# Rows of expert layer 2 gathered by an inverse routing, convolution weights prepared in the embedding, the taps' rest added by VectorE

## Chip, core and metric

One core of a Trainium2 chip runs the whole program, launched once. The engines of the core run beside each other and meet at semaphores: TensorE (PE in the profile; PEld is its loading of stationary weights), VectorE (DVE), ScalarE (ACT), GpSimd (POOL) and SyncE (SP, which here only issues DMAs). The metric is the device time of one execution in microseconds, the median over runs.

## What is computed

The input is 64 images of 3 x 96 x 96. Five stages follow each other on T = 64 x 36 = 2304 tokens of D = 192 values, with a layer norm after each of the last four:

```python
h = tok(x)                                # patches of 16x16 of the image and 4 shifts, layer norm, projection
h = ln(h + dynamic_convolution(h))        # 12 heads, 9 taps, weights of the taps by softmax per token
h = ln(h + experts_with_shared(h))        # 8 experts, top 2, hidden 512, gated, and one shared expert
h = ln(h + attention(h))                  # 12 heads of 64, per image
h = ln(h + (h' + experts(h')))            # second layer; h' = h, own norm, 8 experts, top 2, hidden 768
```

What the second expert layer computes, with `tokens` its normed input:

```python
logits = tokens @ router_w
probs = jax.nn.softmax(logits, axis=-1)
topw, topi = jax.lax.top_k(probs, TOP_K)
topw = topw / jnp.sum(topw, axis=-1, keepdims=True)
gates = gates.at[jnp.arange(T)[:, None], topi].set(topw)
h = jax.nn.silu(jnp.einsum('td,edf->etf', tokens, w1))
y = jnp.einsum('etf,efd->etd', h, w2)
out = jnp.einsum('te,etd->td', gates, y)
return residual + out
```

And the last step of the convolution, for each of the K = 9 taps k: `out += v[l + k - 4] * w[l, :, k]`, where w is a softmax over the nine taps for each token and head.

## The kernel before

Tokens lie in NT = 18 tiles of 128 partitions. The stages run one behind the other; in each, every engine has its own program, in the order in which it is written, and waits on semaphores. A matrix product in full precision is made from 16-bit halves: each operand is split into a high part (by ScalarE) and a low part (the rest, by VectorE or GpSimd), and `five` (L82) issues five products.

**Embedding** (`patch_embedding`, L154). Per tile t: TensorE turns the tile (`turn_x`), ScalarE and VectorE split it (`split_x`, L246 and L325), TensorE projects it, VectorE folds in the mean (`fold`) and counts the statistics of a later tile (`count`). VectorE's order is the loop from L363. GpSimd adds the bias and makes low parts of groups of three tiles. x is held in six buffers.

**Convolution** (`dynamic_convolution`, L605). At its start SP loads the stage's weights (L639 to L643) and then clears the row slots of the next stage in HBM (`clear_slots`, L804). GpSimd sets six padding edges to zero (L656 to L661) and adds two halves into xb (L663 to L667). ScalarE and VectorE split the weights (L686, L708 to L712), then VectorE adds xa (L717) and runs nine multiply-adds on it. In the taps (from L750) VectorE makes `prod[k % 2]`, TensorE adds tiles 0 to 13 of it into PSUM (L800; an identity product), and GpSimd adds tiles 14 to 17 into h (L680; TS = 14). Product k waits until both have used product k-2.

**Experts** (`experts`, L811; called twice, as f0 with a shared expert and as f1 without). The router gives two experts for each token. A row's place is its rank in its expert's list; each list is padded to blocks of 128 rows, at most NB = 43 blocks. The rank is counted with two products against a triangle and against ones (L1135, L1136), and VectorE works out `pos` (L1070) in some thirty small steps. Then GpSimd scatters the rows, their gate and their number into `slots` in HBM with 36 indirect DMAs (L931); SP loads block after block from there into R = 6 buffers xb (L896, L897). For each block, `pipelined` (L123) gives each engine its order. TensorE in step i: turn the rows of block i+3 (L1181), first products of block i+2 (L84 to L88), turn of the hidden values of block i+1 (L1174), second products of block i (L1163). VectorE: low part of the turned rows of block i+3 (L1085), low hidden part of i+1 (L1099), result of block i times its gate into `ys` (L1109). GpSimd sends each result by an indirect DMA to `sums` (L937), and SP reloads the buffer when that send has landed (`reload`, L908). Weights of all experts are split into 16 bits before the first block in f1: ScalarE's half L950 and L951, VectorE's L1012 to L1014; SP holds two buffers of weights and loads expert e when expert e-2 is split (L889). TensorE starts the blocks when all are split and the rows of the first have landed. At the end the rows of `sums` come back (L918).

**Attention** (`attention`, L1259). Its SP program loads sums and then clears the slots once more for f1 (L1385).

The pipeline's loop, in the form that the change extends:

```python
for i in range(-lead, 0):
    peeled(i)
with eng.Fori(0, (n - lead) // r) as q:
    for u in range(r):
        for a, f in stages:
            f(r * q + u + a, (u + a) % r, q + (u + a) // r)
```

## Time and profile before

| | us |
|---|---|
| median of 3 runs | 1297.62 (1295.67 to 1299.86) |
| the profiled execution, its own time | 1293.82 |
| its span | 1292.1 |
| TensorE, VectorE, ScalarE, GpSimd busy in the span | 910.4, 801.6, 569.1, 513.2 |
| mean granted TensorE clock, as a share of full speed | 0.835 |

Where the stages lie in the span: embedding to 101.9, convolution to 238.6, norm and expert layer 1 up to about 560, attention to 980, expert layer 2 to 1276, last norm to the end.

How to read the rows below: in the timeline a row is start and duration in us, engine, line of the kernel, operation, tile written <- tiles read, shape, count; the bracket is the idle time of the engine just before, and what ended it. Durations of a merged row (x8) are sums. In the windows a row is a stretch of the span, its length, then busy time and count for PE, PEld, DVE, ACT and POOL, the granted TensorE clock, the busy share of the 16 DMA engines, and GB/s. No single row bounds the program; each stage has to be read by itself.

### The profile page before, as it was taken

What the parts mean: (1) busy time and instruction counts of PE and PEld (TensorE: products, weight loads), DVE (VectorE), ACT (ScalarE), POOL (GpSimd) and SP (SyncE); (2) the same over time, 40 slices, a digit from 0 to 9 for tenths busy, and PEclk for the clock granted to TensorE, in tenths of its full rate; (3) what the DMA queues carried; (4) which work ended last, traced back from release to release, by engine and by line L of the source; (5) the groups of instructions that cost most, each with busy time, mean ns of one, the idle gap of its engine ahead of it and who ended that gap; (6) DMA issues with size and microseconds to landing.
All of it is one profiled execution on the core that took longest, in us unless ns stands there. A gap on an engine that the chain in (4) does not pass through costs nothing. (4 is left out here: it accounts for less than half of the span.)

```text
span 1292.1 us, 25358 instructions
## 1 busy us (share of the span) xinstructions
PE 910.4 (70%) x8625; PEld 651.9 (50%) x8626; DVE 801.6 (62%) x1389; ACT 569.1 (44%) x1030; POOL 513.2 (40%) x495
## 2 busy tenths in 40 slices
PE   7875639348879999914688888887961009999980
PEld 6872225235545666613355555556751006777760
DVE  6967867676744444755278888889863533333335
ACT  2462210235533333415477777775554214444430
POOL 0133127527202222336455566654783661222221
PEclk9995559759989999957588889998795558999995
DMA  8406000215653222136000000000003531222215
GB/s 238 139 16 147 13 1 0 91 55 169 220 184 90 58 57 57 49 116 132 1 2 2 2 2 2 2 2 2 2 1 130 207 126 43 55 52 54 54 41 168
DMA packets 61641, 89.85 MB, mean 70 GB/s; under 512 B 19037, under 2 KB 53313, under 8 KB 59129
## 3 DMA queue, kind: packets, MB, share of 16 engines
q1 hardware_dynamic: 53696, 73.11, 19.6%
q0 software_dynamic: 7584, 15.62, 3.4%
q8 instruction: 53, 0.87, 0.3%
q14 instruction: 27, 0.22, 0.1%
q10 hardware_dynamic: 281, 0.04, 0.0%
HBM read 60.65 MB, written 27.69 MB: 68 GB/s over the span
## 5 line engine op out<-in xcount | busy, mean ns | idle before, releaser
L937 POOL DMA_INDIRECT sums<-f_ys,f_xb x86 | 85.1, 989 | 333.5 <-DVE f_ys L1109 313.7
L1099 DVE TENSOR_TENSOR f_gl<-f_pt,f_gh 128x512 f16<-128x512 f32 (+1 forms) x104 | 82.8, 796 | 117.5 <-ACT f_gh L987 117.5
L1163 PE MATMUL f_py<-f_w,f_gh 128*128 (+1 forms) x1004 | 118.8, 247 | 6.6 <-DVE h L1104 4.7
L931 POOL DMA_INDIRECT slots<-f_xr,f_pos x72 | 78.3, 1087 | 63.2 <-DVEq L1071 41.9
L1093 DVE SCALAR_TENSOR_TENSOR f_g<-f_ph,f_act 128x512 f32<-128x512 f32 x61 | 42.0, 689 | 91.1 <-ACT f_act L976 91.1
L1163 PEld LDWEIGHTS f_py<-f_w,f_gh 128*128 128x128 f16 x1004 | 88.2, 98 | 10.1 <-DVE f_gl L1099 4.9
L1695 POOL TENSOR_TENSOR at_qsl<-at_qs,at_qsh 128x864 f16<-128x864 f32 x32 | 58.3, 1822 | 79.4 <-ACT at_qsh L1525 62.1
L976 ACT ACTIVATE f_act<-f_ph 128x512 f32<-128x512 f32 x61 | 36.4, 597 | 119.4 <-PE f_ph L88 119.1
L1174 PE MATMUL f_pt<-ident,f_g 128*128 128x128 f32 x502 | 72.1, 273 | 12.1 <-DVE f_gl L1099 12.1
L987 ACT ACTIVATE f_gh<-f_pt 128x512 f16<-128x512 f32 (+1 forms) x104 | 71.3, 686 | 13.2 <-PE f_pt L1174 13.2
L1174 PEld LDWEIGHTS f_pt<-ident,f_g 128*128 128x128 f32 x502 | 60.6, 141 | 29.9 <-DVE f_g L1093 14.2
L1699 POOL TENSOR_TENSOR at_sm<-at_sm,at_rs 72x864 f32<-72x864 f32 x32 | 56.9, 1779 | 41.6 <-DVE at_rs L1623 41.6
L1181 PE MATMUL f_px<-ident,f_xb 128*128 128x128 f32 x86 | 24.4, 283 | 67.9 <-DMA f_xb<-slots 65.9
L1691 POOL TENSOR_TENSOR at_ss<-at_ss,at_sq 128x288 f32<-128x288 f32 x80 | 64.0, 801 | 17.3 <-ACT at_sq L1507 9.1
L84 PE MATMUL f_ph<-f_w,f_xsh 128*128 x172 | 62.4, 363 | 10.3 <-issue 6.9
L968 ACT ACTIVATE f_xsh<-f_px 128x256 f16<-128x256 f32 x86 | 33.0, 384 | 81.6 <-PE f_px L1182 81.6
L85 PE MATMUL f_ph<-f_w,f_xsl 128*128 x172 | 61.8, 359 | 0.0
L86 PE MATMUL f_ph<-f_w,f_xsh 128*128 x172 | 61.8, 359 | 0.0
L87 PE MATMUL f_ph<-f_w,f_xsh 128*128 x172 | 61.7, 359 | 0.0
L88 PE MATMUL f_ph<-f_w,f_xsl 128*128 x172 | 61.6, 358 | 0.0
L1163 PE MATMUL f_py<-f_w,f_gl 128*128 (+1 forms) x502 | 58.8, 247 | 0.0
L800 PE MATMUL dc_banks<-dc_prod,ident 128*128 128x384 f32 x126 | 43.9, 506 | 19.4 <-DVE dc_prod L754 19.4
(390 smaller groups left out, 2887.2 us busy)
## 6 DMA issues: line engine op xcount, KB each, us to landing
room<-in_f_w SPq DMA_DIRECT2D x9, 1408.0 KB, 7.1
room<-in_f_w SPq DMA_DIRECT2D x8, 1344.0 KB, 7.2
pp_x<-in_x SPq DMA_DIRECT2D x18, 480.0 KB, 3.5
f_xb<-slots SPq DMA_DIRECT2D x86, 96.0 KB, 1.9
slots<-fill SPq DMA_DIRECT2D x10, 679.0 KB, 13.7
f_xr<-sums SPq DMA_DIRECT2D x4, 1152.0 KB, 7.1
pp_wl<-in_tok_w SPq DMA_DIRECT2D x5, 720.0 KB, 14.7
f_xb<-slots SPq DMA_DIRECT2D x86, 33.0 KB, 1.9
```

Of the source, the lines that this page charges most:

```text
L84: nc.tensor.matmul(out, xh[:, 0], ah, start=start, stop=False)
L85: nc.tensor.matmul(out, xl[:, 0], ah, start=False, stop=False)
L86: nc.tensor.matmul(out, xh[:, 0], al, start=False, stop=False)
L87: nc.tensor.matmul(out, xh[:, 1], b, start=False, stop=False)
L88: return nc.tensor.matmul(out, xl[:, 1], b, start=False, stop=True)
L931: nc.gpsimd.indirect_dma_start(out=slots, out_offset=bass.IndirectOffsetOnAxis(ap=pos[:, a, t:t + 1], axis=0), in_=xr[:, a, t, :], in_offs ...
L937: nc.gpsimd.indirect_dma_start(out=sums, out_offset=bass.IndirectOffsetOnAxis(ap=xb[u][:, ROW + DB - 1:ROW + DB].bitcast(I32), axis=0), in ...
L987: nc.scalar.activation(gh[:, u % 2], pt[:].rearrange("p (m q) -> p m q", m=nm), ACT.Copy).then_inc(gh_done, 1)
L1099: TT(gl[:, u % 2], pt[:].rearrange("p (m q) -> p m q", m=nm), gh[:, u % 2], ALU.subtract).then_inc(gl_done, 1)
L1163: ins = nc.tensor.matmul(py[:, 0:D], a[:, v, k, :], w[:, e, o + k * D:o + (k + 1) * D], start=(j == 0 and k == 0), stop=(j == 2 and k == n ...
L1174: ins = nc.tensor.transpose(pt[:, k * P:(k + 1) * P], g[v][:, k * P:(k + 1) * P], ident[:])
L1691: nc.gpsimd.tensor_tensor(to, to, sq[k % NM - 1][:], ALU.add).then_inc(sq_used, 1)
```

## The change

Five edits.

1. The convolution's weights and its zero edges become a `ConvolutionInputs` object. SP loads the weights in the embedding, behind the load of x tile 6; GpSimd sets the edges before its first wait; ScalarE converts in step 9 of the embedding's loop, VectorE in step 10. The start of the convolution has neither.
2. In the taps VectorE adds tiles 14 to 17 itself (`add_rest`), that of product k-1 behind product k. GpSimd has no part in them.
3. f1 scatters no rows. SP writes the 192 values of each token twice (once for each of its two experts) into `table` in HBM at the layer's start; the row ends (the last 64 values again, gate and number; 66 values) follow once the gates are known. From `pos` VectorE and GpSimd make 0/1 and numbered matrices by block and by place in the block, and TensorE multiplies them (36 products of 86 columns), which gives for each place of each block the row of the table that belongs there. GpSimd gathers each block from the table with an indirect DMA: in step i it sends block i and then gathers block i+5. Every expert has at least one block now (the first constant is -1). Empty places point to spare rows, which are cleared in the convolution (`clear_table`), and attention clears no slots.
4. f1 has four buffers for weights in place of two (two lie in the place of experts 4 to 7). Experts 1 to 7 are split in VectorE's first eight steps of the block loop, 4 to 7 in ScalarE's too; TensorE waits for expert n before block n. The first six steps of the loop are written out for this (`head`).
5. Router before splits: in f1 VectorE and ScalarE run the routing before the first split.

```diff
+def unrolled(n, r, *stages):
+
+    for i in range(-max(a for a, _ in stages), n):
+        for a, f in stages:
+            if 0 <= i + a < n:
+                f(i + a, (i + a) % r, (i + a) // r)
...
+    def sync(self, sp):
+        dr = self.dr
+        sp.dma_start(self.wst[:], dr["dc_w"]).then_inc(self.w_in, 16)
+        sp.dma_start(self.ptb[:], rows(dr["dc_ptb"], 1)).then_inc(self.w_in, 16)
+        sp.dma_start(self.wdw[:], dr["dc_dw"]).then_inc(self.bias_in, 16)
+        sp.dma_start(self.wpb[:], dr["dc_pwb"]).then_inc(self.bias_in, 16)
+        sp.dma_start(self.akb[:], rows(dr["dc_akb"], P)).then_inc(self.bias_in, 16)
+
+    def gpsimd(self):
+        for edge in (self.xa[:, 0:PAD, :], self.xa[:, NT + PAD:NTP, :], self.xb[:, 0:PAD, :], self.xb[:, HT + PAD:HTP, :],
+                     self.v[:, 0:PAD, :], self.v[:, NT + PAD:NTP, :]):
+            self.nc.gpsimd.memset(edge, 0.0)
+
+    def scalar(self, act):
+        act.wait_ge(self.w_in, 32)
+        self.nc.scalar.activation(self.wh[:], self.wst[:], ACT.Copy, scale=WS)
+        self.nc.scalar.activation(self.pth[:], self.ptb[:], ACT.Copy, scale=WS).then_inc(self.w_hi, 1)
+
+    def vector(self, dve):
+        nc, at = self.nc, 2 * P + 2 * HA * K + D
+        dve.wait_ge(self.w_hi, 1)
+        nc.vector.scalar_tensor_tensor(self.ptl[:], self.ptb[:], WS, self.pth[:], ALU.mult, ALU.subtract)
+        nc.vector.scalar_tensor_tensor(self.wl[:], self.wst[:], WS, self.wh[:], ALU.mult, ALU.subtract).then_inc(self.w_lo, 1)
+        dve.wait_ge(self.w_lo, 1)
+        nc.vector.tensor_copy(self.wh[DB:P, at:], self.wl[DB:P, at:])
+        dve.wait_ge(self.bias_in, 48)
...
+                if t == R:
+                    cv.sync(sp)
...
+                if i == HT + 1:
+                    cv.vector(dve)
...
-            for k in range(K):
-                pool.wait_ge(prod_done, k + 1)
-                if k:
-                    pool.wait_ge(prod_used, k)
-                nc.gpsimd.tensor_tensor(h[:, TS:], h[:, TS:], prod[k % 2][:, TS:], ALU.add).then_inc(prod_used, 1)
...
-            dve.wait_ge(bias_in, 64)
-            dve.wait_ge(w_hi, 1)
-            ch.link(nc.vector.scalar_tensor_tensor(wl[:], wst[:], WS, wh[:], ALU.mult, ALU.subtract))
-
-            ch.link(nc.vector.tensor_scalar(pth[:], ptb[:], WS, None, ALU.mult))
-            nc.vector.scalar_tensor_tensor(ptl[:], ptb[:], WS, pth[:], ALU.mult, ALU.subtract)
-            nc.vector.tensor_copy(wh[DB:P, O_PT + D:], wl[DB:P, O_PT + D:]).then_inc(w_ready, 1)
-
-
-            dve.wait_ge(edges, 1)
...
+            def add_rest(k):
+                dve.wait_ge(prod_done, k + 1)
+                if k:
+                    dve.wait_ge(prod_used, k)
+                nc.vector.tensor_tensor(h[:, TS:], h[:, TS:], prod[k % 2][:, TS:], ALU.add).then_inc(prod_used, 1)
...
+            add_rest(K - 1)
...
+        if not shared:
+            wst += [w[:, e:e + 2].rearrange("p e c -> p (e c)")[:, 0:2 * (2 * nw + n2)].bitcast(F32) for e in (6, 4)]
+        buffer_of = lambda e: (e % 2, e // 2) if shared else (e, 0) if e < 4 else (e % 2, e // 2 - 1)
...
             load_weights(sp, 0)
+            if not shared:
+                for a in range(2):
+                    sp.dma_start(table_rows[:, :, a, 0:D], x[:]).then_inc(table_in, 16)
             load_weights(sp, 1)
...
+                load_weights(sp, 2)
+                load_weights(sp, 3)
+                sp.wait_ge(rows_copied, 1)
+                sp.wait_ge(rows_marked, 1)
+                sp.wait_ge(routed, 1)
+                for a in range(2):
+                    sp.dma_start(table_rows[:, :, a, D:D + ROW - P], xr[:, a]).then_inc(table_in, 16)
+                for e, done in ((4, 1), (5, 2), (6, 5), (7, 6)):
+                    sp.wait_ge(w_split, done)
+                    load_weights(sp, e)
...
+                nc.gpsimd.tensor_copy(xr[:, 1, :, 0:DB], x[:, :, P:D]).then_inc(rows_marked, 1)
+                nc.gpsimd.iota(codes_i[:], pattern=[[1, 2]], base=1, channel_multiplier=2).then_inc(iotas_set, 1)
+                nc.gpsimd.iota(tiles_i[:], pattern=[[1, NT]], base=0, channel_multiplier=0).then_inc(iotas_set, 1)
+                nc.gpsimd.iota(none_i[:], pattern=[[0, QB], [P, RING]], base=2 * T + 1, channel_multiplier=1).then_inc(iotas_set, 1)
+                pool.wait_ge(iotas_set, 3)
+                nc.gpsimd.tensor_copy(codes[:], codes_i[:]).then_inc(codes_set, 1)
+                nc.gpsimd.tensor_copy(tiles[:], tiles_i[:]).then_inc(codes_set, 1)
+                nc.gpsimd.tensor_copy(none[:], none_i[:].rearrange("p a b -> p (a b)")).then_inc(codes_set, 1)
+                pool.wait_ge(consts_in, 16)
+                nc.gpsimd.tensor_copy(counted[:], consts[:, E + NT:]).then_inc(counted_set, 1)
+
+                pool.wait_ge(codes_set, 3)
+                pool.wait_ge(mask_set, 1)
                 for a in range(2):
-                    nc.gpsimd.indirect_dma_start(out=slots, out_offset=bass.IndirectOffsetOnAxis(ap=pos[:, a, t:t + 1], axis=0),
-                                                 in_=xr[:, a, t, :], in_offset=None).then_inc(scattered, 16)
+                    nc.gpsimd.tensor_tensor(right[:, a, :, 0, :], right[:, a, :, 0, :],
+                                            tiles[:].rearrange("p (t a) -> p t a", a=1).to_broadcast([P, NT, NB]), ALU.mult).then_inc(right_set, 1)
+                pool.wait_ge(table_in, 64)
+                pool.wait_ge(placed, 1)
...
+            def gather(n, u, q):
+                if q:
+                    pool.wait_ge(y_sent[u], 16 * q)
+                nc.gpsimd.indirect_dma_start(out=xb[u][:], out_offset=None, in_=table,
+                                             in_offset=bass.IndirectOffsetOnAxis(ap=place[:, n:n + 1], axis=0)).then_inc(x_in[u], 16)
+
+            if shared:
+                pipelined(pool, NB, R, (0, send))
+            else:
+                unrolled(NB, R, (0, send), (R - 1, gather))
...
+            def split_expert(e):
+                b, i = buffer_of(e)
+                act.wait_ge(w_in[b], 16 * (i + 1))
+                if e >= 4:
+                    act.wait_ge(w_split, 4)
+                nc.scalar.activation(w[:, e, 0:2 * nw], wst[b][:, 0:2 * nw], ACT.Copy, scale=WS)
+                nc.scalar.activation(w[:, e, O_2H:O_2L], wst[b][:, 2 * nw:], ACT.Copy, scale=WS).then_inc(w_hi, 1)
+
+            def next_expert(n, u, q):
+                if type(n) is int and 4 <= n + 1 < E:
+                    split_expert(n + 1)
...
+                where = pos[:].rearrange("p a t -> p (a t)")
+                nc.vector.tensor_scalar(pos_i[:, 0], where, 7, None, ALU.arith_shift_right)
+                ch.link(nc.vector.tensor_scalar(pos_i[:, 1], where, P - 1, None, ALU.bitwise_and))
+                ch.link(nc.vector.tensor_copy(pos_f[:], pos_i[:]))
+                spread = lambda a, n: a.rearrange("p (t a) -> p t a", a=1).to_broadcast([P, a.shape[1], n])
+                repeat = lambda a, n: a.rearrange("p (a q) -> p a q", a=1).to_broadcast([P, n, a.shape[1]])
+                dve.wait_ge(counted_set, 1)
+                ch.link(TT(right[:, :, :, 0, :].rearrange("p a t n -> p (a t) n"), repeat(counted[:, 0:NB], 2 * NT), spread(pos_f[:, 0], NB), ALU.is_equal))
+                dve.wait_ge(codes_set, 3)
+                for a in range(2):
+                    ins = nc.vector.tensor_scalar(right[:, a, :, 1, :], right[:, a, :, 0, :], codes[:, a:a + 1], None, ALU.mult)
+                ins.then_inc(mask_set, 1)
+                for a in range(2):
+                    for b in range(2):
+                        t = slice(b * HT, (b + 1) * HT)
+                        TT(left[:, a, t, :], repeat(counted[:, NB:], HT), spread(pos_f[:, 1, a * NT:(a + 1) * NT][:, t], P), ALU.is_equal).then_inc(left_set, 1)
...
+                dve.wait_ge(found_done, 1)
+                ch.link(nc.vector.tensor_copy(found[:], py[:, 0:2 * NB].rearrange("p (k n) -> p k n", k=2)))
+                ch.link(nc.vector.scalar_tensor_tensor(empty[:], found[:, 1], 0.0, none[:, 0:NB], ALU.is_equal, ALU.mult))
+                ch.link(nc.vector.scalar_tensor_tensor(found[:, 0], found[:, 0], 2.0 * P, found[:, 1], ALU.mult, ALU.add))
+                ch.link(nc.vector.scalar_tensor_tensor(found[:, 0], found[:, 0], -1.0, empty[:], ALU.add, ALU.add))
+                nc.vector.tensor_copy(place[:], found[:, 0]).then_inc(placed, 1)
+                split_expert(0)
...
+                pipelined(dve, NB, R, (3, rows_lo), (1, hidden_lo_of(NS)), (0, share), (3, next_expert), head=1)
...
+                pe.wait_ge(mask_set, 1)
+                pe.wait_ge(right_set, 2)
+                for a in range(2):
+                    for t in range(NT):
+                        if t % HT == 0:
+                            pe.wait_ge(left_set, 2 * a + t // HT + 1)
+                        ins = nc.tensor.matmul(py[:, 0:2 * NB], left[:, a, t, :], right[:, a, t, :, :], start=(a == t == 0), stop=(a == 1 and t == NT - 1))
+                ins.then_inc(found_done, 1)
...
+                    if not shared:
+                        pe.wait_ge(w_split, n + 1 if type(n) is int and n < E else E)
...
-                pe.wait_ge(x_in[u], 32 * (q + 1))
+                pe.wait_ge(x_in[u], (32 if shared else 16) * (q + 1))
...
+            pipelined(pe, NB, R, (3, rows_in), (2, first_of(NS, sorted_rows, by_block)), (1, turn_of(NS)), (0, second_of(NS, by_block)), head=1 - shared)
...
-            clear_slots(sp, slots, fill, filled)
-            sp.wait_ge(filled, 16 * RING)
...
-    d["consts"] = np.concatenate([np.arange(E, 0, -1), P * np.arange(NT), np.arange(NB)]).astype(np.float32)
+    d["consts"] = np.concatenate([np.arange(E, 0, -1), [-1], P * np.arange(1, NT), np.arange(NB), np.arange(P)]).astype(np.float32)
```

## Rows read from the trace of the kernel before

**Rows 1.** Windows: embedding, 70 to 80 us, columns as told above.

```profile
70.00:80.00 10.00, 9.23 (x108) 8.80 (x107) 9.67 (x28) 6.26 (x12) 2.84 (x4) 1.00 0.01 2
```

**Rows 2.** Timeline: start of the convolution, GpSimd and VectorE.

```profile
101.93 0.52 POOL L656 MEMSET dc_xa<- 128x512 f32 x1 [6.10 <-POOLq L159]
...
105.29 3.32 POOL L663 TENSOR_TENSOR dc_xb<-xx 64x1664 f32<-64x1664 f16 x1
...
106.34 3.10 DVE L708 SCALAR_TENSOR_TENSOR dc_wl<-dc_wst,dc_wh 128x784 f16<-128x784 f32 x1 [7.33 <-DMA dc_ptb<-in_dc_ptb]
...
108.68 3.94 POOL L664 TENSOR_TENSOR dc_xb<-xx 64x1664 f32<-64x1664 f16 x1
...
114.31 2.56 DVE L717 TENSOR_TENSOR dc_xa<-xx 128x2304 f32<-128x2304 f16 x1
...
117.57 1.42 DVE L723 TENSOR_SCALAR dc_ca<-dc_xa,dc_wdw 128x2304 f32<-128x2304 f32 x1
```

**Rows 3.** Timeline: three moments of the taps.

```profile
195.35 4.36 DVE L754 TENSOR_TENSOR dc_prod<-dc_v,dc_kern 128x3456 f32<-128x3456 f32 x1 [2.88 <-PE dc_banks L800]
...
210.58 3.76 DVE L754 TENSOR_TENSOR dc_prod<-dc_v,dc_kern 128x3456 f32<-128x3456 f32 x1 [1.70 <-POOL h L680]
...
225.31 4.78 PE L800 MATMUL dc_banks<-dc_prod,ident 128*128 128x384 f32 x14 [0.68 <-DVE dc_prod L754]
```

**Rows 4.** Timeline: expert layer 2 from the router to the first block.

```profile
986.21 0.17 PE L88 MATMUL f_ph<-f_rh,xx 128*128 128x8 f16 x1
...
994.25 0.30 DVE L1022 TENSOR_SCALAR f_lg<-f_ph 128x144 f32<-128x144 f32 x1
...
1006.78 0.17 DVE L1070 CAST f_pos<-f_m 128x18 int32<-128x18 f32 x1
...
1060.44 0.96 POOL L931 DMA_INDIRECT slots<-f_xr,f_pos x1 [0.30 <-issue]
...
1065.39 0.45 PE L1181 MATMUL f_px<-ident,f_xb 128*128 128x128 f32 x1 [63.79 <-DMA f_xb<-slots]
```

**Rows 5.** Timeline: block loop of expert layer 2.

```profile
1080.19 0.33 PE L84 MATMUL f_ph<-f_w,f_xsh 128*128 x1 [0.39 <-issue]
...
1234.64 0.27 PE L1181 MATMUL f_px<-ident,f_xb 128*128 128x128 f32 x1
...
1239.29 0.41 DVE L1109 TENSOR_SCALAR f_ys<-f_py,f_xb 128x192 f32<-128x192 f32 x1
...
1240.49 0.96 POOL L937 DMA_INDIRECT sums<-f_ys,f_xb x1 [3.04 <-DVE f_ys L1109]
...
1243.05 0.27 PE L1181 MATMUL f_px<-ident,f_xb 128*128 128x128 f32 x1
...
1247.56 0.34 PE L84 MATMUL f_ph<-f_w,f_xsh 128*128 x1 [0.15 <-issue]
```

**Rows 6.** Timeline: one expert's split, ScalarE and VectorE.

```profile
1019.01 1.48 ACT L950 ACTIVATE f_w<-room 128x1536 f16<-128x1536 f32 x1 [15.60 <-DMA room<-in_f_w]
...
1021.58 0.96 DVE L1012 SCALAR_TENSOR_TENSOR f_w<-room,f_w 128x768 f16<-128x768 f32 x1 [6.71 <-ACT f_w L951]
...
1023.52 1.36 DVE L1014 SCALAR_TENSOR_TENSOR f_w<-room,f_w 128x1152 f16<-128x1152 f32 x1
```

**Rows 7.** Windows: loads of weights (986), writes of slots (114).

```profile
114.00:118.00 4.00, 3.66 (x20) 2.07 (x21) 3.86 (x5) 0.66 (x2) 0.22 (x1) 0.50 1.17 219
986.00:991.00 5.00, 0.37 (x15) 0.28 (x11) 0.00 (x0) 2.54 (x2) 0.00 (x0) 0.50 0.82 348
```

**Rows 8.** Page: DMA queue of SP (packets, MB, share); landing of weights.

```profile
q1 hardware_dynamic: 53696, 73.11, 19.6%
...
room<-in_f_w SPq DMA_DIRECT2D x8, 1344.0 KB, 7.2
```

**Rows 9.** Source views of L931 (scatters) and L937 (sends): issue to landing.

```profile
DMA to landing us min/median/max: 2.4/3.1/8.1
DMA to landing us min/median/max: 2.3/2.3/6.3
```

More of the change, by code:

```diff
@@ L602, in _, with dynamic_convolution @@
                     ins.then_inc(t_done, 1)
-def dynamic_convolution(nc, dr, h, xh, xl, ident, ones16, slots, fill):
+def dynamic_convolution(nc, cv, h, xh, xl, ident, ones16, slots, table, fill):
     ctx = ExitStack()
@@ L808, in clear_slots, with clear_table, experts @@
                      fill[:, u:u + 1, :].to_broadcast([P, len(range(u, NB, RING)), ROW])).then_inc(filled, 16)
-def experts(nc, dr, x, h, xh, xl, idents, slots, sums, tag, hid, gated, shared, room, prepare=None, regroup=None, later=None):
+def clear_table(sp, table, fill, filled):
+    spare = table[2 * T:2 * T + RING * P, :].rearrange("(b p) c -> p b c", p=P)
+    sp.dma_start(spare[:, :, 0:D], fill[:, :, 0:D]).then_inc(filled, 16)
+    sp.dma_start(spare[:, :, D:D + ROW - P], fill[:, :, P:ROW]).then_inc(filled, 16)
+def experts(nc, dr, x, h, xh, xl, idents, slots, table, sums, tag, hid, gated, shared, room, prepare=None, regroup=None, later=None):
     ident, tri, ones16 = idents
@@ L851, in experts @@
         ys = [sb(f"ys{u}", [P, D]) for u in range(R)]
-        w_in = [sem(f"w_in{u}") for u in range(2)]
+        w_in = [sem(f"w_in{u}") for u in range(len(wst))]
         (w_split, w_hi, r_in, r_hi, r_ready, l_done, l_out, link, centred, exp_done, both_done, rank_done, consts_in) = (
@@ L888, in _ @@
                 first_loads(sp)
-            for e in range(2, ne):
-                sp.wait_ge(w_split, e - 1)
-                load_weights(sp, e)
-            sp.wait_ge(scattered, 16 * 2 * NT)
+            if shared:
+                for e in range(2, ne):
+                    sp.wait_ge(w_split, e - 1)
+                    load_weights(sp, e)
+                sp.wait_ge(scattered, 16 * 2 * NT)
+            else:
+                load_weights(sp, 2)
[7 more added lines that the diff above has]
+                    sp.wait_ge(w_split, done)
+                    load_weights(sp, e)
             def load(n, u, q):
@@ L897, in load @@
                 sp.dma_start(xb[u][:, D:D + ROW - P], slots[at, P:ROW]).then_inc(x_in[u], 16)
-            for n in range(R):
-                load(n, n, 0)
+            if shared:
+                for n in range(R):
+                    load(n, n, 0)
             if regroup is not None:
@@ L1051, in _ @@
             for a, mk in ((0, m1), (1, m2)):
-                nc.vector.scalar_tensor_tensor(xr[:, a, :, D], mk[:], 1.0 / WS, rd[:], ALU.mult, ALU.mult)
+                ins = nc.vector.scalar_tensor_tensor(xr[:, a, :, D if shared else DB], mk[:], 1.0 / WS, rd[:], ALU.mult, ALU.mult)
+            if not shared:
+                ins.then_inc(routed, 1)
             dve.wait_ge(rank_done, 1)
@@ L1076, in _ @@
             nc.vector.tensor_copy(eb[:], ebf[:]).then_inc(table_done, 1)
-            dve.wait_ge(rows_copied, 1)
-            if not shared:
-                for e in range(1, ne):
-                    split_weights(e % 2, e // 2)
+            if shared:
+                dve.wait_ge(rows_copied, 1)
+            else:
+                dve.wait_ge(found_done, 1)
[5 more added lines that the diff above has]
+                split_expert(0)
             def rows_lo(n, u, q):
@@ L1256, in hooks, with attention @@
         return {"sync": sync, "scalar": hi, "vector": lo}
-def attention(nc, dr, h, h2, xx, ident, ident16, slots, sums, fill, w):
+def attention(nc, dr, h, h2, xx, ident, ident16, sums, w):
     ctx = ExitStack()
@@ L1763, in build @@
         h2 = stack.enter_context(nc.sbuf_tensor("h2", [P, NT, D], F32))
-        attention(nc, dr, h, h2, xx, ident, ident16, slots, sums, fill, at_w)
+        attention(nc, dr, h, h2, xx, ident, ident16, sums, at_w)
         recycle_semaphores(nc)
-        experts(nc, dr, h2, h, xh, xl, idents, slots, sums, "f1_", HID1, False, 0, room)
+        experts(nc, dr, h2, h, xh, xl, idents, slots, table, sums, "f1_", HID1, False, 0, room)
         normalise(nc, h, h, "n5_", out=out.rearrange("t p d -> p t d"))
```

176 lines of the change are left out of this document (111 added, 65 removed).

## Prediction

> **What bounds the kernel now.** The time is a chain of stages, each with its own limit, so I read first the timeline of each stage that the change touches, engine by engine, and in each row the bracket that says what ended the idle time before it. In the embedding VectorE is busy 9.67 of 10 us, TensorE 9.23 and ScalarE 6.26 [rows 1]: VectorE sets the pace. At the start of the convolution VectorE and GpSimd take turns: a subtraction of 784 columns takes 3.10 us, and it ends 0.83 us after GpSimd's addition, which began before it, has ended (105.29 + 3.32 = 108.61, then 109.44) [rows 2]. In the taps VectorE's product (3.76 us) waits 1.70 us each time for GpSimd's addition, while TensorE needs 4.78 us for its sums [rows 3]. In expert layer 2, the routing is known at 1006.95, but the first row block is turned at 1065.39: 36 scatters, the last at 1060.44, and their landing stand between [rows 4]. After that TensorE bounds the 43 blocks: from block 3 (1080.19) to block 42 (1247.56) it is 167.4 / 39 = 4.29 us a block [rows 5].
>
> **Embedding.** VectorE gets three instructions more. The subtraction of 784 columns is priced by the one of 768, 0.96 us [rows 6], so 0.97; the other two, 192 columns on few partitions, cost at most 0.41 each by a 192-column one [rows 5]. VectorE has no room [rows 1], so nearly all of it lengthens the stage: I take +1.5 us, bounds +1.0 and +3.2 (one collision with GpSimd of 1.4 added). ScalarE's two conversions go into its free time, 3.7 of 10 us [rows 1]. The five loads (0.42 MB) go out behind the first x tiles, ahead of all that wait for a free buffer; I take them as hidden, and as +1.2 us (at 348 GB/s [rows 7]) if the first loads are what the stage waits for. The memsets only write, and come before GpSimd's first wait.
>
> **Start of the convolution.** Now the first multiplication of the convolution starts at 117.57, 15.6 us after the stage's first instruction (101.93). Afterwards neither memsets nor weights stand before it. What is left: GpSimd's four additions for xb (3.3, 3.1 alone, and two in the 1.7 us up to 114.31: 8.1 us) and VectorE's sum for xa with its two copies (114.31 to 117.57: 3.3 us) [rows 2]. As both run from the first moment and exclude each other, they add up: 11.4 us. The start is then 101.93 + 11.4 = 113.3, or 4.2 us earlier; with the +1.5 of the embedding the net is **-2.7 us**. Bounds: if they ran side by side, 12.3 us earlier, net -10.8; if nothing is won, +1.5. I take the exclusion, since the 3.10 us of the subtraction can't be had otherwise. The Trainium skill ("SBUF — State Buffer", on contention) says that a VectorE instruction with two inputs in SBUF and a GpSimd one that reads SBUF hold one port pair as an exclusive lock for a whole instruction. The trace agrees.
>
> **Taps.** GpSimd's addition of 768 columns goes to VectorE. At 3.76 us for 3456 columns it costs 0.84 there. The first products stay bound by TensorE: product 2 starts at 195.35 when TensorE frees the buffer [rows 3], products 3 and 4 each one TensorE sum later, about 4.6 us (4.78 with its latency): 199.9 and 204.6. From there the pace is VectorE's 3.76 + 0.84 = 4.6, not 5.46: product 8 starts at 204.6 + 4 x 4.6 = 223.0. Before, it starts three taps of 5.46 behind product 5 (210.58), at 226.96 [rows 3]. That is **-4.0 us**; with TensorE's 4.78 as the pace, -3.2; with 4.5, -4.4. GpSimd no longer runs here, so no lock.
>
> **Expert layer 2, until the first block.** The routing needs no weights now: it starts when TensorE's router products end, 986.4, not at 994.25 behind the first split, and takes 12.7 us to the positions: 999.1 [rows 4]. Behind it VectorE gets 1548 and 2 x 774 columns (3.3 us), four comparisons of 1152 (4.9 us), all at 1.07 ns a column by rows 6 and 3, beside two GpSimd products of 774 (1.7 us each by rows 3, in turns with the comparisons), then TensorE's last nine products and five small steps (2.4 us): the places are there at about 1014. It is late next to the **table**. All on one SP queue, in this order: weights 0 (1.38 MB), the rows twice (3.54 MB), weights 1 to 3 (4.13 MB), and the row ends (4608 packets of 264 B). Loads run at 348 GB/s, writes of 776 B rows at 219 [rows 7]: 4.0 + 16.2 + 11.9 us. For the ends: at that write rate by bytes 5.6 us, by packets (57 ns each per queue engine) 16.3 us. The page's hardware queue has 53696 packets of 1361 B in 19.6% of 16 engines' span, 75 ns each [rows 8]; the line through 57 and 75 ns gives 41 ns at 264 B, so 11.7 us. From 982.5 this ends at **1026.3** (1012 if everything ran at 348 GB/s, when the places would bind; 1031 by packets). A gather is then issued and lands; a send lands after 2.3 us, a scatter after 3.1 in the median [rows 9]. I take 2.45, nearer to the send, as both have one clear queue. First turn at 1028.9, against 1065.39: -36.5 us.
>
> **The first eight blocks.** They now share VectorE with the splits, 3.3 us each (1021.58 to 1024.88) [rows 6]. Block n needs weights n (each expert now has at least one block). Counted from VectorE's part of block 0, splits 1 and 2 end at 3.3 and 7.1; split 3 stands behind the first hidden part (whose chain is products at the low clock, Silu, transposes and copy): 13.6; split 4 waits for ScalarE's half (2.6 us [rows 6]): 19.6; split 5: 24.6; weights 6 may be loaded only after split 4, land 6 us later (7.2 in the median, often two at once [rows 8]), then ScalarE, so 32.3; split 7: 37.3. Block 7's products start at 38.9, that is 1028.9 + 1.5 + 38.9 = 1069.3. Before: 1080.19 + 4 x 4.29 = 1097.4. So **-28.1 us** of the 36.5 are left.
>
> **The loop.** Here is what the change moves past: GpSimd issues gather n+5 behind send n, and a send waits for block n's result. Before, SP loaded a block as soon as the send six blocks earlier had landed. Let TensorE turn block n+3 at 1234.64. The result of block n is ready at 1239.70 (+5.06), its send starts at 1240.49 (+0.79) [rows 5]. A DMA of GpSimd takes 0.96 us and the next starts 0.30 later [rows 4]. Gather n+5 starts at +7.11, lands at +9.56, and is seen at +9.61. TensorE wanted it at 1243.05 (+8.41) [rows 5]. So two blocks take 9.61 us, not 2 x 4.29: +0.515 a block, over 35 blocks **+18.0 us**. With 2.3 us of landing +15.4; with 3.1, +29.4. Who waits for it: TensorE in order, products, transposes and everything behind. TensorE is then busy 4.2 us in 4.8; the granted clock was 1.00 at 9.23 us in 10 [rows 1], and I expect the same here.
>
> Everything else is nothing: the clearing of slots that attention loses ran beside it on the otherwise idle DMA queues, the extra clearing of the table runs under the convolution. The end of the layer is the same.
>
> **Sum.** -2.7 - 4.0 - 28.1 + 18.0 = -16.8 us. The profiled execution took 1293.82 us (span 1292.1), so it would become 1277.0; it lies 3.8 us under the median of the three runs, 1297.62, by which I state the time: 1280.8.
>
> **Rivals.** (a) *The gathers don't hold the loop*, because they land within 1.25 us or the two-block slack is larger: the term +18.0 is gone, 1262.8. Against it: no DMA of GpSimd in the trace lands under 2.3 us [rows 9]. 20%. (b) *The short row ends are slow.* If a write of 264 B takes twice the 41 ns, the table ends 11.7 us later: 1292.5. No row shows such writes. 10%. The Trainium skill ("DMA: Bandwidth & Descriptors", specifications) says that transfers under 512 B make a DMA engine read, modify and write; by that rule this rival would hold, and no row here can show it. (c) *The gather takes the gain away*: slower. Its rows of 1032 B are read from HBM, and that landing is not in the trace. Every us of landing costs 0.5 us a block, 17.5 in all. All other terms give -34.8, so 0.99 us a block are free, reached at a landing of 3.44 us; at 4.5 us it is +53.9 - 34.8 = +19, 1317. For it: single sends took up to 6.3 and scatters up to 8.1 us; against: their medians [rows 9]. 9%. (d) *It doesn't do what it says*: the splits or the places bind longer than I think, and the first block's gain is half: 1281 + 14 = 1295. 6%.
>
> **Numbers.** My forecast, with its own bounds 1270 to 1292, holds 55%. Predicted: 1281 us. The range takes in (a) and (b): 1262 to 1293. This kernel's measurement can tell 0.3%, 3.9 us: faster is under 1293.7, slower over 1301.5. Faster: 55 + 20 + 10 = 85%. Same: (d), 6%. Slower: (c), 9%.
>
> **What would show it.** VectorE's first multiplication of the convolution 4.2 us closer to the stage's start; 4.6 us between products of the taps, with no GpSimd; the first turn of layer 2 at 1029 less what came before (6.7 us), ended by a gather; GpSimd's gather issued 1.26 us behind the send and TensorE's turns ended by it in the loop, 4.8 us a block. I am wrong if the turns don't wait for gathers, if the table's writes end before 1015 or after 1035 on that scale, or if TensorE's clock falls in the loop.

## The result, and the profile after

| | us, median | runs | ratio to before, 95% interval |
|---|---|---|---|
| before, all of its runs beside this kernel | 1295.04 | 12 | |
| changed | 1305.81 | 12 | 1.0086, 1.0067 to 1.0105 |
| changed, profiled execution | 1304.47 (span 1302.7) | 1 | span before: 1292.1 |

The kernel became slower by 0.86%, about 11 us. Predicted were 1281 us, a range of 1262 to 1293, and a chance of 0.85 for faster. The prediction was wrong in its sign, so I went through the stages in the same order as in the prediction and read what each was worth.

**Convolution.** Timeline of VectorE and GpSimd at the start of the convolution, and of VectorE in the taps (columns: start and duration in us, engine, line, operation, result<-operands, count, and in brackets the idle time ahead and who ended it):

```profile
103.41 5.62 DVE L739 TENSOR_TENSOR cv_xa<-xx 128x2304 f32<-128x2304 f16 x1 [3.06 <-PEq L209]
...
106.69 5.52 POOL L704 TENSOR_TENSOR cv_xb<-xx 64x1664 f32<-64x1664 f16 x1
109.06 3.30 DVE L740 COPY cv_xa<-cv_xa 128x256 f32<-128x256 f32 x1
...
112.40 0.76 DVE L741 COPY cv_xa<-cv_xa 128x256 f32<-128x256 f32 x1
...
113.20 1.83 DVE L745 TENSOR_SCALAR dc_ca<-cv_xa,cv_wdw 128x2304 f32<-128x2304 f32 x1
...
192.50 3.76 DVE L782 TENSOR_TENSOR dc_prod<-cv_v,dc_kern 128x3456 f32<-128x3456 f32 x1 [2.55 <-PE dc_banks L828]
...
197.16 3.76 DVE L782 TENSOR_TENSOR dc_prod<-cv_v,dc_kern 128x3456 f32<-128x3456 f32 x1
...
232.36 1.66 DVE L556 BATCH_NORM_STATS2 n_st<-h 128x6 f32<-128x192 f32 x6 [0.31 <-PEq L667]
```

The first copy of 256 columns takes 3.30 us at 109.06, and ends 0.15 us after an addition of GpSimd that ran from 106.69 to 112.21; the same copy took 0.30 us in the kernel before, where no GpSimd ran beside it (at 116.91). The two engines take turns, as assumed. By the Trainium skill ("SBUF — State Buffer", who interferes with whom) a copy of VectorE that uses both port pairs is held by GpSimd for a whole instruction as well; the rows agree. The first multiplication stands at 113.20 instead of 117.57 [rows 2]. In the taps products follow each other in 4.66 us (192.50 to 197.16), not 5.46. The first statistics behind the convolution come at 232.36; before they came at 238.85. That is 6.5 us, where the prediction had 2.7 + 4.0 = 6.7.

That the two sums are so close is in part luck, as two misses cancel. The start took 9.9 us (from 103.30, its first instruction), not 11.4, so that its net gain was 4.4 us and not 2.7; of these 4.4, 1.0 was gone again when the taps began (first product at 181.65 for 185.04). From the first to the last product's start the taps took 38.8 us instead of 41.9: 3.1 us won, not 4.0.

**Expert layer 2, until its first blocks.** Timeline, from the places to block 7's products:

```profile
1002.15 0.18 DVE L1240 CAST f_place<-f_found 128x43 int32<-128x43 f32 x1
...
1017.66 1.07 POOL L1038 DMA_INDIRECT f_xb<-table,f_place  x1 [20.25 <-DMA table<-f_xr]
...
1020.92 0.45 PE L1357 MATMUL f_px<-ident,f_xb 128*128 128x128 f32 x1 [20.15 <-issue]
...
1064.92 0.32 PE L1357 MATMUL f_px<-ident,f_xb 128*128 128x128 f32 x1 [1.77 <-DMA f_xb<-table,f_place]
1065.79 0.33 PE L84 MATMUL f_ph<-f_w,f_xsh 128*128 x1 [0.44 <-issue]
```

The places are there at 1002.3, and the first gather waits for the table until 1017.66. The first turn comes at 1020.92 instead of 1065.39 [rows 4]: 44.5 us earlier, or 38.0 without the convolution's 6.5 (predicted 36.5). The row above 1065.79 is the turn of block 8, which goes ahead of block 7's products. In the kernel before, these products started at 1097.54:

```profile
1097.54 0.33 PE L84 MATMUL f_ph<-f_w,f_xsh 128*128 x1 [0.18 <-issue]
```

They come 31.8 us earlier, 25.3 without the convolution's 6.5 (predicted 28.1). Of these 25.3, 2.1 us lie ahead of the layer: its first instruction comes 8.6 us earlier (971.50 for 980.11), not 6.5, which is within the scatter of single profiles (a second one of the changed kernel has 973.87). Counted from that instruction, the first turn is 35.9 us earlier and block 7's products 23.1.

So at block 7 the changed kernel is nearly 32 us ahead, and at the end of the span 10.6 us behind. All of that is lost in 35 blocks.

**The loop.** The closed chain, timeline of four engines:

```profile
1227.48 0.32 PE L1357 MATMUL f_px<-ident,f_xb 128*128 128x128 f32 x1 [1.48 <-DMA f_xb<-table,f_place]
...
1228.46 0.33 PE L84 MATMUL f_ph<-f_w,f_xsh 128*128 x1 [0.55 <-issue]
...
1232.78 0.41 DVE L1270 TENSOR_SCALAR f_ys<-f_py,f_xb 128x192 f32<-128x192 f32 x1
...
1234.01 0.99 POOL L1032 DMA_INDIRECT sums<-f_ys,f_xb  x1 [4.13 <-DVE f_ys L1270]
...
1235.30 0.97 POOL L1038 DMA_INDIRECT f_xb<-table,f_place  x1 [0.30 <-issue]
...
1238.03 0.33 PE L1357 MATMUL f_px<-ident,f_xb 128*128 128x128 f32 x1 [1.29 <-DMA f_xb<-table,f_place]
...
1257.94 0.33 PE L84 MATMUL f_ph<-f_w,f_xsh 128*128 x1
```

Read it from top to bottom: a turn that a gather released (block 37), the result of block 34 ready at 1233.19, its send 0.82 later, the gather of block 39 1.29 behind the send, and 2.73 later the next turn that waits. Two blocks take 10.55 us here. The last row is the start of block 42's products. The source view of the gathers gives their landing:

```profile
DMA to landing us min/median/max: 2.7/2.8/8.6
```

The source view of the first transpose of each turn in layer 2 shows how often it waits, 29 times and 49.5 us in all for a gather (for a group: idle time in us and times; weight loads are counted with the matmuls):

```profile
L1357 PE MATMUL f_px<-ident,f_xb x43: 272/323/476, 1020.9 to 1253.2; 128*128 128x128 f32 x43
its engine sat idle before it (us, times) until:
  issue: 67.8, 22
  DMA f_xb<-table,f_place: 49.5, 29
```

And this is what I had excluded. Windows (busy us and count of TensorE, its weight loads, VectorE, ScalarE, GpSimd; then the granted clock, the DMA share and GB/s), and one block's transposes at the low clock:

```profile
1140.00:1180.00 40.00, 32.97 (x278) 26.18 (x276) 12.42 (x22) 15.40 (x31) 13.71 (x14) 0.97 0.13 39
1180.00:1220.00 40.00, 31.09 (x234) 23.54 (x235) 11.05 (x21) 13.12 (x27) 13.71 (x14) 0.92 0.15 44
```

```profile
1136.72 0.33 PE L1357 MATMUL f_px<-ident,f_xb 128*128 128x128 f32 x1 [1.55 <-DMA f_xb<-table,f_place]
...
1140.12 1.49 PE L1350 MATMUL f_pt<-ident,f_g 128*128 128x128 f32 x6
...
1148.87 0.33 PE L1357 MATMUL f_px<-ident,f_xb 128*128 128x128 f32 x1 [1.47 <-DMA f_xb<-table,f_place]
...
1159.66 0.32 PE L1357 MATMUL f_px<-ident,f_xb 128*128 128x128 f32 x1 [1.55 <-DMA f_xb<-table,f_place]
```

Before, the granted clock was 1.00 in every window of the loop from 1100 on. Here it falls to 0.5 (1.2 GHz) for 3 to 4 us at a time, three times after 1100 (from 1138, 1183 and 1217); six transposes take 1.49 instead of 0.82 us, and the two blocks around it 12.15 us (1136.72 to 1148.87), the next two 10.79. A second profile of the changed kernel has only two such falls behind block 8, from 1083 and 1097, each right behind a wait of 2.2 to 2.4 us, and none after 1101: how often the clock falls differs from execution to execution.

### The profile page after: what moved, and what is told of

The parts are those of the page before. It is cut to its first block and busy times, and to the rows that moved or that the text cites. A ratio compares the mean times of both kernels' runs of the same rounds, so it can differ in the third digit from the quotient of the medians.

```text
span 1302.7 us, 25132 instructions
## 1 busy us (share of the span) xinstructions
PE 913.7 (70%) x8661; PEld 649.8 (50%) x8662; DVE 822.3 (63%) x1412; ACT 567.1 (44%) x1031; POOL 482.0 (37%) x502
## 5 line engine op out<-in xcount | busy, mean ns | idle before, releaser
L1254 DVE SCALAR_TENSOR_TENSOR f_g<-f_ph,f_act 128x512 f32<-128x512 f32 x61 | 42.1, 689 | 91.1 <-ACT f_act L1096 91.1
L1246 DVE TENSOR_TENSOR f_xsl<-f_px,f_xsh 128x256 f16<-128x256 f32 x86 | 36.1, 420 | 49.9 <-ACT f_xsh L1088 49.7
L1038 POOL DMA_INDIRECT f_xb<-table,f_place x43 | 43.8, 1019 | 33.0 <-DMA table<-f_xr 20.3
```

## The experiments

All ratios are to the kernel before, measured beside each, with a 95% interval.

**1. Gather ahead of the send.** The whole edit:

```diff
-                unrolled(NB, R, (0, send), (R - 1, gather))
+                unrolled(NB, R, (R - 1, gather), (0, send))
```

> In the changed kernel GpSimd puts gather n+5 ahead of send n instead of behind it; nothing else. My theory: the loop is held by one closed chain over two blocks, a turn that a gather released, 5.7 us to the result, 0.82 to the send, 1.28 to the gather, 2.9 to the next turn (10.7 us, 5.35 a block). With the new order the gather waits for the landing of send n-1 alone: the chain becomes 5.7 + 0.82 + 2.3 (landing) + 2.9 = 11.7 us over three blocks, 3.9 a block, so TensorE's 4.29 binds again: 35 blocks x (5.55 - 4.29) = 44 us less, about 1261, and no stretch of the loop at the low clock. Rival 1: the gathers themselves (43 DMAs more on GpSimd's queue, rows read from HBM) slow the loop, whatever their order: above 1290. Rival 2: the gather ahead of the send now delays the send, and half comes back: about 1283.

Measured: 1257.79 us, 0.9713 (0.9683 to 0.9742). Timeline of GpSimd and TensorE:

```profile
1146.30 0.27 PE L1357 MATMUL f_px<-ident,f_xb 128*128 128x128 f32 x1
...
1148.15 0.99 POOL L1032 DMA_INDIRECT sums<-f_ys,f_xb  x1 [1.28 <-DVE f_ys L1270]
...
1150.56 0.27 PE L1357 MATMUL f_px<-ident,f_xb 128*128 128x128 f32 x1
1150.75 0.97 POOL L1038 DMA_INDIRECT f_xb<-table,f_place  x1 [1.61 <-DMA sums<-f_ys,f_xb]
```

The gather now waits for the landing of the send before it (1.61 us of idle time ahead of it), and the turns wait for nothing: 1146.30 to 1150.56 is 4.26 us, and the clock is 1.00 from 1060 on. Products of block 7 start at 1059.09 and those of block 42 at 1210.54, which is 4.33 a block. The gathers are as many as before, land in the same 2.8 us in the median, and the loop runs at TensorE's pace, so both rivals fall. One line of order was worth 48 us, or 3.7%: 40.7 in the loop (192.15 to 151.45 us from block 7's products to block 42's) and 6.7 ahead of block 7's products, where gathers 5 to 7 stand behind sends too. With the gather ahead of the send the change gains about what I had summed up for it: 1262.8 had been the time of the rival in which gathers don't hold the loop.

**2. Eight row buffers, with the order of the change.**

```diff
-    R = RING
+    R = RING if shared else RING + 2
```

> The changed kernel with eight row buffers (and results) in expert layer 2 instead of six; the gather stays behind the send, now gather n+7 behind send n. My theory: the same closed chain of 10.7 us now spans four blocks instead of two, 2.7 us a block, under TensorE's 4.29, so it holds nothing: 42 to 48 us less, 1258 to 1264, the same as with the gather ahead of the send. Rival: what helped there was that the gather is issued earlier relative to its own send on GpSimd's queue, and the order costs the same with more buffers: 1300 or more.

Measured: 1256.14 us, 0.9713 (0.9687 to 0.9740). The gather still stands 1.29 us behind the send:

```profile
1119.13 0.27 PE L1357 MATMUL f_px<-ident,f_xb 128*128 128x128 f32 x1
1120.90 0.99 POOL L1032 DMA_INDIRECT sums<-f_ys,f_xb  x1 [2.00 <-DVE f_ys L1270]
1122.19 0.97 POOL L1038 DMA_INDIRECT f_xb<-table,f_place  x1 [0.30 <-issue]
1123.29 0.27 PE L1357 MATMUL f_px<-ident,f_xb 128*128 128x128 f32 x1
```

The same result as by the order. What counts is thus neither the place on GpSimd's queue nor the gather's price alone, but over how many blocks the chain closes.

**3. The same chain in the kernel before, without a gather.** SyncE's reload of a block's rows waits for one send more:

```diff
-                sp.wait_ge(y_sent[u], 16 * (q + 1))
+                if shared:
+                    sp.wait_ge(y_sent[u], 16 * (q + 1))
+                else:
+                    v = (u + 1) % R
+                    sp.wait_ge(y_sent[v], 16 * (q + 1 + (u + 1) // R))
```

> The kernel before, in which only the reload of a block's rows in expert layer 2 waits for the landing of the send of one block later. No gather is in it. My theory (a chain that is closed over two blocks holds the loop, whatever kind of DMA is in it): turn to result 5.1 to 5.7, to the send 0.82, its landing 2.3, load 1.9 = 10.1 to 10.7 us for two blocks, 5.05 to 5.35 a block instead of 4.29, over 37 blocks 28 to 39 us more, and up to 6 more if the clock falls in TensorE's gaps: about 1330. Rival: the gather is what slows the loop, and a load by SyncE has slack enough: 1297, no change.

Measured: 1366.17 us, 1.0551 (1.0519 to 1.0583), 70 us more. The direction is mine, the size is not. Timeline of one round, and four windows:

```profile
1203.48 0.33 PE L1185 MATMUL f_px<-ident,f_xb 128*128 128x128 f32 x1 [2.11 <-DMA f_xb<-slots]
1204.47 0.33 PE L84 MATMUL f_ph<-f_w,f_xsh 128*128 x1 [0.55 <-issue]
...
1208.78 0.41 DVE L1113 TENSOR_SCALAR f_ys<-f_py,f_xb 128x192 f32<-128x192 f32 x1
...
1209.99 0.96 POOL L941 DMA_INDIRECT sums<-f_ys,f_xb  x1 [6.08 <-DVE f_ys L1113]
1212.49 0.33 SPq L896 DMA_DIRECT2D f_xb<-slots  x1
...
1214.99 0.33 PE L1185 MATMUL f_px<-ident,f_xb 128*128 128x128 f32 x1 [2.12 <-DMA f_xb<-slots]
```

```profile
1100.00:1150.00 50.00, 37.54 (x278) 27.94 (x279) 12.19 (x22) 15.19 (x32) 7.68 (x8) 0.90 0.13 35
1150.00:1200.00 50.00, 38.28 (x287) 29.27 (x285) 13.64 (x24) 15.75 (x32) 7.68 (x8) 0.90 0.14 37
1200.00:1250.00 50.00, 38.48 (x305) 29.43 (x302) 14.11 (x25) 16.73 (x34) 7.68 (x8) 0.93 0.14 39
1250.00:1300.00 50.00, 37.11 (x288) 28.60 (x288) 14.13 (x26) 15.89 (x32) 7.68 (x8) 0.93 0.14 39
```

The round is 5.71 (turn to result) + 0.80 + 2.50 (send until the reload is issued) + 2.50 (two loads, one behind the other, until the turn) = 11.51 us, 5.75 a block; I had 10.1 to 10.7. Over 37 blocks that is (5.75 - 4.29) x 37 = 54 us. The rest is the clock: 0.90, 0.90, 0.93 and 0.93 in the four windows from 1100 to 1300 are 50 x (0.10 + 0.10 + 0.07 + 0.07) = 17 us of work at full clock. So a chain closed over two blocks slows this loop, whether a gather of GpSimd or a load by SyncE is in it, and here, where TensorE waited for 2 us in each round, its clock fell more often.

**4. TensorE's gaps filled.** In the changed kernel:

```diff
             def rows_in(n, u, q):
+                if not shared:
+                    for k in range(8):
+                        nc.tensor.transpose(ph[1 - u % 2][0][:, 3 * P:4 * P], ident[:], ident[:])
                 pe.wait_ge(x_in[u], (32 if shared else 16) * (q + 1))
```

> The changed kernel, in which TensorE makes eight transposes of the identity into an unused part of PSUM ahead of each wait for a gathered block (0.11 us each, 0.9 us a block, inside the gap of 1.2 to 1.7 us), so that its gap is short. The records of the changed kernel show the granted clock at 0.91 to 0.98 in five of the ten 20-us windows of the loop, worth 5.2 us of work at full clock. My theory: these falls belong to the gaps and lie on the chain: with the gaps filled the clock is 1.00 throughout and the time 3 to 5 us less, 1301 to 1303. Rival 1: the work at the low clock is not on the chain: no change, 1305 to 1307. Rival 2: the extra transposes get in the way of the chain themselves: up to 0.9 x 20 = 18 us more, 1320.

Measured: 1302.16 us, 1.0049 (1.0028 to 1.0069). That was 3.6 us under the changed kernel, but not beside it on one chip, so I ran both again side by side:

> The changed kernel as it is, to stand on the same chip beside the one with TensorE's gaps filled. Both theories: ratio to the kernel before 1.008 to 1.009, about 1306.

> The changed kernel with TensorE's gaps filled by eight transposes of the identity, beside the changed kernel. My theory (the low clock lies on the chain): 3 to 5 us less than the changed kernel on the same chip, 0.2 to 0.4%. Rival: the 3.6 us between the first two measurements was the difference of two chips: within 1 us of each other.

Measured: 1307.68 us and 1.0095 (1.0074 to 1.0115) for the changed kernel, 1303.64 us and 1.0060 (1.0041 to 1.0080) with the gaps filled: 4.0 us less. The last of the windows above, with the gaps filled (its second measurement; all five from 1060 to 1250 have a clock of 1.00):

```profile
1180.00:1220.00 40.00, 37.26 (x324) 30.87 (x324) 12.38 (x22) 14.36 (x30) 14.81 (x16) 1.00 0.14 40
```

The clock is full, TensorE is busy for 37 of 40 us instead of 31 to 33, and the time is less although TensorE does more. From block 7's products to block 42's the loop took 192.15 and 191.26 us in the two profiles of the changed kernel, and 188.76 and 187.67 with the gaps filled. Some 4 of the 42 us that the loop costs are thus the clock's. The two intervals overlap a little, but the difference was nearly the same both times, and the three falls in the profile above lengthen their rounds by 1.3 to 1.5 us each.

**5. The convolution's part alone.** The kernel before with the edits to the embedding and the convolution, with nothing of expert layer 2 and no clearing of the table. Its last lines:

```diff
+        cv_stack = ExitStack()
+        cv = ConvolutionInputs(nc, dr, cv_stack)
-        patch_embedding(nc, dr, h, xx, (ident, ident16, tri, ones16), fill)
-        dynamic_convolution(nc, dr, h, xh, xl, ident, ones16, slots, fill)
+        patch_embedding(nc, dr, h, xx, (ident, ident16, tri, ones16), fill, cv)
+        dynamic_convolution(nc, cv, h, xh, xl, ident, ones16, slots, fill)
```

> The kernel before with only the convolution's part of the change: its weights and edges made ready beside the embedding, and VectorE adding the four tiles of each tap. My theory: what the stage wins (first statistics of the norm behind it 6.5 us earlier in the profile of the changed kernel) reaches the end whole, as all later stages wait on it: -6.5 us, 0.5%, about 1289 to 1291. Rival: later stages have waits of their own (loads of weights) that take it back: within 0.2%, 1295 to 1298.

Measured: 1286.84 us, 0.9934 (0.9910 to 0.9958), 5 to 12 us less. Its first statistics behind the convolution start at 231.63:

```profile
231.63 1.66 DVE L548 BATCH_NORM_STATS2 n_st<-h 128x6 f32<-128x192 f32 x6 [0.31 <-PEq L659]
```

That is 7.2 us before the 238.85 of the kernel before. As far as the interval can tell, this part reaches the end whole.

**6. Row ends ahead of the weights of experts 1 to 3.** SyncE's order, in the changed kernel:

```diff
-            load_weights(sp, 1)
+            else:
+                load_weights(sp, 1)
...
-                load_weights(sp, 2)
-                load_weights(sp, 3)
...
                     sp.dma_start(table_rows[:, :, a, D:D + ROW - P], xr[:, a]).then_inc(table_in, 16)
+                for e in (1, 2, 3):
+                    load_weights(sp, e)
```

> In the changed kernel SyncE writes the short row ends of the table ahead of the weights of experts 1 to 3 (4.13 MB, 11.9 us at 348 GB/s); nothing else. My theory: the first gather is held by the table alone (the places are there 15 us earlier). The table ends about 11.9 us earlier, the first turn comes at about 1009 instead of 1020.9; the splits for blocks 1 to 3 then take part of it back, since their weights land 2 to 4 us later. The loop behind is one closed chain and passes the gain on: 8 to 12 us less, about 1295. Rival: the weights and splits of the first blocks bind as much as the table, so block 7 starts when it did: no change, 1303 to 1306.

Measured: 1304.63 us, 1.0066 (1.0046 to 1.0085): no gain that can be told. Timeline:

```profile
1008.32 1.07 POOL L1039 DMA_INDIRECT f_xb<-table,f_place  x1 [9.08 <-DMA table<-f_xr]
...
1015.27 0.45 PE L1358 MATMUL f_px<-ident,f_xb 128*128 128x128 f32 x1 [12.66 <-issue]
...
1021.25 1.15 ACT L1068 ACTIVATE f_w<-f_w 128x1152 f16<-128x1152 f32 x1
1022.30 0.36 ACT L1089 ACTIVATE f_xsh<-f_px 128x256 f16<-128x256 f32 x1
```

The table was ready 9.3 us earlier (1008.32 for 1017.66), but the first gather then lands among three loads of weights and takes 7 us instead of 3.3, and ScalarE touches block 0 only after its split of expert 3. Block 7's products start at 1067.17, 93.8 us behind the layer's first instruction; in the changed kernel it was 94.3.

**7. ScalarE's splits between the blocks.** With the gather ahead of the send, first with SyncE's order of the change, then with the row ends ahead:

```diff
-                if type(n) is int and 4 <= n + 1 < E:
+                if type(n) is int and n + 1 < E:
...
-                for e in range(4):
-                    split_expert(e)
+                split_expert(0)
```

> Gather ahead of the send, as before, and ScalarE splits the weights of experts 1 to 3 between its parts of the first blocks (as it does for 4 to 7) instead of all ahead of block 0; the order of SyncE is that of the changed kernel. My theory: ScalarE had ended those splits about 10 us before the table was written, so nothing was waiting for them: no change, 1255 to 1260. If its splits now come late for blocks 1 to 3: up to 5 us more.

> The same with the row ends written ahead of the weights of experts 1 to 3. In the run with the row ends first alone, the first turn came 5.6 us earlier (1015.3), but ScalarE took block 0's rows only after its split of expert 3, whose weights had landed at 1019.9. My theory: it was this order on ScalarE that ate the gain; without it block 0 to 3 run 4 to 6 us earlier and the loop, no longer held by gathers, passes it on: 1251 to 1254. Rival: the weights themselves (5.5 MB in all, however ordered) bind the first blocks: 1256 to 1260, as with the gather first alone.

Measured: 1261.96 us, 0.9751 (0.9725 to 0.9776), and 1256.90 us, 0.9701 (0.9675 to 0.9727). The first lost some 5 us against experiment 1, the end of what I had allowed for, though the two intervals overlap (in its profile block 7's products start 94.9 us behind the layer's first instruction, for 87.8 in experiment 1); the second took them back and won nothing clear beyond experiment 1. In the first, ScalarE's half of each split stands behind its part of a block, and VectorE's half waits for that one (2.00 us for expert 1's, at 1021.57). In the second the first turn comes at 1016.49, 7.2 us behind its gather, and block 7 no earlier than in experiment 1 (turns at 1054.55 and 1052.26). So neither the table's end nor ScalarE's order holds block 7 there. Weights and splits together are what is left; this is argued, as no run took either away.

## Why the prediction was wrong

| step | predicted us | measured us, by the profile |
|---|---|---|
| embedding and convolution | -2.7 - 4.0 | -6.5 |
| expert layer 2 until block 7's products | -28.1 | -25.3 |
| loop, blocks 7 to 42 | +18.0 | +42.1 |
| sum | -16.8 | +10.3 (span +10.6) |

The loop's row: products of block 7 to those of block 42 took 1257.94 - 1065.79 = 192.15 us, and 1247.56 - 1097.54 = 150.02 before. The first two rows hold up less well than their sums: the first is two misses that cancel (4.4 for 2.7, less 1.0, and 3.1 for 4.0), and of the second 2.1 us came ahead of the layer.

**What held.** GpSimd and VectorE taking turns at the start of the convolution, though not its price; the pace of the taps without GpSimd (4.6 forecast, 4.66 measured); the table as the last thing before the first gather (its end at 1026.3 less 6.7 = 1019.6 forecast, 1017.66 measured); and the mechanism of the loop, gather n+5 behind send n, one chain closed over two blocks. Experiments 1 and 2 break this chain in two ways and find the same time, 1256 to 1258, close to the 1262.8 of rival (a). Had the gathers not held the loop, the sum of everything else would have been forecast within 0.5%.

**What failed** is one term, "So two blocks take 9.61 us, not 2 x 4.29: +0.515 a block, over 35 blocks +18.0 us". It was 42.1. The mechanism and the sign of the term were right, its size was not, and with it the sign of the whole. Three sizes in it were wrong:

- *The way from a turn to a result*, "+5.06". I took it from a turn of the kernel before that had waited for nothing, and from the shortest of them: over blocks 11 to 42 it is 5.06 to 5.68 us there, 5.20 in the median. A turn that a gather released is followed by the next products 0.98 us later (1227.48 to 1228.46), not 0.33, and the result comes after 5.71 us (5.74 in the median of 18 such turns). Experiment 3 has 0.99 and 5.71 as well, in the kernel before. It is +0.65 a round, 0.14 of it by the row that I chose.
- *The landing*, "2.45", nearer to the send's 2.3 than to the scatter's 3.1. The gather took 2.8 in the median, and from its issue to a turn that waited it was 2.73 to 2.99 us from block 17 on, where I had 2.50. Some +0.4 a round. The bound was right ("with 3.1, +29.4"), the choice within it was not.
- *The clock*, "I expect the same here", from a stretch in which TensorE was busy for 9.23 of 10 us. In the loop it came to 31 to 33 of 40, and the granted clock fell to 0.5 for a few us at a time. Experiment 4 prices this at 4 us. The text did name it as a way to be wrong, but gave it neither a price nor a chance.

Together: rounds in which the clock didn't fall take about 10.75 us (1126.05 to 1136.72 is 10.67, 1148.87 to 1159.66 is 10.79). (10.75 - 9.61) / 2 x 35 = 20 us, and 4 for the clock: 24 us more than forecast, of the 24.1 that are to be explained.

The same chain also stood where the prediction had no term for it, in the first eight blocks. From the first turn to block 7's products it forecast 1.5 + 38.9 = 40.4 us; it was 44.9, and 39.3 and 38.6 in experiments 1 and 2, where the chain is open.

**The rivals.** (c), the gather takes the gain away, named the right place and the right sign, with 9%. Its price was tied to the landing alone, with a break-even at 3.44 us (3.41 by its own terms: 2.45 + (34.8 - 18.0) / 17.5). The landing stayed at 2.8 in the median and the sign turned over all the same, because every other part of the closed chain counts as much: all other terms gave -34.8, so a round could grow to 8.58 + 2 x 0.99 = 10.57 us, whatever grew in it. (b) fell: 264-byte rows moved at 121 and 106 GB/s, as the windows of the changed kernel show in which the weights of expert 3 had landed (by 1007.91):

```profile
1006.00:1010.00 4.00, 0.00 (x0) 0.00 (x0) 0.00 (x0) 2.38 (x3) 0.00 (x0) 0.50 1.16 121
1010.00:1014.00 4.00, 0.00 (x0) 0.00 (x0) 0.00 (x0) 0.45 (x1) 0.00 (x0) 0.50 1.06 106
```

By 264 B x 16 engines / 113 GB/s a packet takes 37 ns, if nothing else moved then, where I had interpolated 41. The Trainium skill ("DMA: Bandwidth & Descriptors", specifications) has the DMA engines read, modify and write below 512 B. If they do here, it is no doubling of the 41 ns, as the table was ready at 1017.66 and not 11.7 us later. (d) had a small share: 5 us of the gain until block 7 were missing (23.1 for 28.1), 0.6 of them at the first turn (35.9 for 36.5). The rest came back in experiments 1 and 2, so it lay with the gathers, and not with the splits or places that (d) names. Part of it is gather 6, which took 8.6 us to land among the loads of weights; it was issued 4.0 us earlier with the order of experiment 1 (1040.25 for 1044.28), and block 7 then was 6.7 us earlier.

## What to carry to other kernels

When a buffer's refill moves behind another instruction of the same queue, write the closed chain down as a sum over all its engines, count the blocks over which it closes, and compare its price per block with the pace of the bound engine; where the chain's price is not clearly the lower one, put the refill ahead of that instruction or add buffers. Here the chain cost 5.4 us a block against a pace of 4.3, and either remedy (the order, or two buffers more) was worth 48 us. Price such a chain with rows of an engine that has waited, since from a turn that had waited to the result it took 5.74 us instead of 5.20 here, and give the clock of a TensorE with gaps a term of its own.

## What the hardware showed that I had not expected

The granted clock fell to 0.5 now and then in a loop in which TensorE waited 1.2 to 1.7 us for a gather in most rounds; in the same loop with eight small transposes ahead of each wait it stayed at 1.00, and the kernel with more work for TensorE was 4 us faster. Between a turn that had to wait for its DMA and the next products TensorE needs some 0.5 us more than without the wait (median 1.00 us, 0.85 to 1.14, over 18 turns; 0.47, 0.33 to 0.88, over 32 turns of the kernel before), with nothing in the profile that it waits for; filling the gap ahead of the wait doesn't change it (1137.37 to 1138.46 in experiment 4). What it is stays open. And a gather of 132 KB that lands in 2.8 us takes 7 to 8.6 us beside loads of weights.
